# Attention groups reordered: values product at row 6, O products behind rows, low parts of rows ahead of the second keys', first X product one row sooner

**Profile.** One profiled execution on the slowest core, in us unless ns is written; L12 is line 12 of the kernel. 1 busy time (PEld: TensorE's weight loads), 2 busy tenths in 40 slices (PEclk: granted clock), 3 DMA queues, 4 the chain that ended last, 5 costly groups with the idle time before them and its releaser, 6 DMA issues. The chain is left out here.

```text
span 726.6 us, 11775 instructions
## 1 busy us (share of the span) xinstructions
PE 657.1 (90%) x3868; PEld 562.0 (77%) x3868; DVE 480.9 (66%) x1289; ACT 395.0 (54%) x884; POOL 290.7 (40%) x259
## 2 busy tenths in 40 slices
PE   8899977599899999999989999999998997989990
PEld 5678855488798889879879888987987987677870
DVE  6734469666857757767785775776778777854444
ACT  4345424575756747656575674765657554344430
POOL 1265356464354324326435433432643000066325
PEclk9789999799999999999999999999999999999995
DMA  8946541521403213032030321303113000956634
GB/s 296 345 126 148 117 149 48 123 65 32 103 1 73 50 53 72 1 102 56 19 102 2 73 53 49 74 1 102 43 32 73 1 1 28 318 189 175 128 95 144
DMA packets 36747, 66.50 MB, mean 92 GB/s; under 512 B 5904, under 2 KB 17040, under 8 KB 36560
## 3 DMA queue, kind: packets, MB, share of 16 engines
q1 hardware_dynamic: 32176, 53.42, 25.1%
q0 software_dynamic: 4512, 12.33, 7.7%
HBM read 37.68 MB, written 11.27 MB: 67 GB/s over the span
## 5 line engine op out<-in xcount | busy, mean ns | idle before, releaser
L1429 ACT ACTIVATE at_probs<-at_S,at_low 128x128 f32<-128x128 f32 (+7 forms) x128 | 95.3, 745 | 45.6 <-DVE at_low L1557 45.4
L1568 DVE TENSOR_TENSOR at_pt<-at_TR,at_pt 128x512 fp32r<-128x512 f32 (+1 forms) x192 | 100.5, 551 | 23.0 <-ACT at_pt L1438 20.7
L1557 DVE CUSTOM_DVE_ANT_0 at_S<-at_S,st_mask 128x128 f32<-128x128 f32 (+7 forms) x128 | 96.3, 752 | 6.1 <-PE at_S L1668 5.9
L1438 ACT ACTIVATE at_pt<-at_TR 128x512 fp32r<-128x512 f32 (+1 forms) x192 | 87.0, 490 | 22.8 <-PE at_TR L1699 22.2
L1699 PE MATMUL at_TR<-all_consts,at_probs 128*128 128x128 f32 x576 | 84.5, 274 | 13.5 <-DVE at_pt L1568 12.3
L603 POOL DMA_INDIRECT f_rows<-xn_dram,f_sources x62 | 59.6, 962 | 74.0 <-DVE f_sources L818 44.1
L1699 PEld LDWEIGHTS at_TR<-all_consts,at_probs 128*128 128x128 f32 x576 | 66.6, 140 | 23.1 <-issue 17.0
L212 POOL TENSOR_TENSOR st_rot<-st_rot,st_cs 128x512 f32<-128x512 f32 x15 | 19.4, 1290 | 156.1 <-ACT st_x L1452 151.7
L1666 PE MATMUL at_S<-all_qk 128*128 128x512 f32 (+1 forms) x192 | 72.9, 379 | 8.6 <-DVE at_v L1615 8.4
L1390 POOL TENSOR_TENSOR st_rot<-st_rot 128x512 f32<-128x512 f32 x28 | 35.6, 1292 | 80.2 <-ACT st_rot L1471 80.2
L1667 PE MATMUL at_S<-all_qk 128*128 128x512 f32 (+1 forms) x192 | 67.3, 350 | 0.0
(11 more groups left out here) (223 smaller groups left out, 1733.0 us busy)
## 6 DMA issues: line engine op xcount, KB each, us to landing
all_qk<-st_rot SPq DMA_DIRECT2D x120, 128.0 KB, 2.4
un_w_routed<-in_w_ffn SPq DMA_DIRECT2D x16, 768.0 KB, 11.5
y_dram<-f_rows SPq DMA_DIRECT2D x30, 256.0 KB, 2.5
st_raw_qk<-in_w_qk SPq DMA_DIRECT2D x9, 512.0 KB, 3.6
st_raw_vo<-in_w_v SPq DMA_DIRECT2D x8, 256.0 KB, 2.9
st_raw_vo<-in_w_o SPq DMA_DIRECT2D x8, 256.0 KB, 2.9
f_w_raw<-in_w_ffn SPq DMA_DIRECT2D x4, 384.0 KB, 4.1
xn_dram<-f_rows SPq DMA_DIRECT2D x3, 512.0 KB, 8.0
```

Source lines behind the costliest of these rows:

```text
L1429: act.activation(probs_of(i, n), scores_of(i, n), ACT.Exp, bias=low[:, i % 4:i % 4 + 1], scale=-1.0, accum_out=total[:, i % 4:i % 4 + 1]). ...
L1438: act.activation(pt_cells(HI, i // QT, kt0, n, i % QT), TR[:, (BATCH[i] + c) % 2, 0:n, :], ACT.Copy)\
L1557: dve.tensor_tensor_reduce(scores_of(i, n), scores_of(i, n), mask[:, N - n:N], 1.0, 3.0e38, ALU.add, ALU.min, low[:, i % 4:i % 4 + 1]).the ...
L1568: dve.tensor_tensor(pt_cells(LO, i // QT, kt0, n, i % QT), TR[:, (BATCH[i] + c) % 2, 0:n, :], pt_cells(HI, i // QT, kt0, n, i % QT).bitcas ...
```

**Starting point.**

| what | value |
|---|---|
| median of three runs | 727.13 us (727.12 to 728.06) |
| the profiled execution | 728.31 us, its span 726.6 us |
| TensorE (PE) busy | 657.1 us, 90% |
| VectorE (DVE) busy | 480.9 us, 66% |
| ScalarE (ACT) busy | 395.0 us, 54% |
| GpSimd (POOL) busy | 290.7 us, 40% |
| mean granted clock of TensorE | 0.966 |
| longest PE waits from 150 to 590 us, by kind | transposes L1699 on DVE at_pt L1568: 12.1 us in 13 |
| | products L1666 on DVE at_ot L1605: 2.4 us in 7 |

**Computes.**

```python
# x: 1024 tokens x 256 features, after a layer norm; 16 heads, DS = DG = 64, DV = 128
qs, ksem = x @ wq_sem, x @ wk_sem                    # per head 64 columns
qg, kg = _rope(x @ wq_geo), _rope(x @ wk_geo)
v = x @ wv
scores = g * (qs @ ksem.T) / 8 + (1.0 - g) * (qg @ kg.T) / 8
scores = where(causal, scores, NEG_INF)
out = (softmax(scores) @ v) @ wo                     # summed over the heads
```

**Patch.** BESIDE and the four tables of parts get new entries. The values product of the second head's first half, ("PV", 2), moves from step (1, 5) to (1, 6), with ("W", 2, 0) behind that row's transposes; ("W", -1, 0) and ("W", -1, 1) move behind the transposes of rows 2 and 3; the first ("X", 0, 0) goes one row sooner, and ("X", 1, 0) too; ("S", 0, 1) goes to (1, 0). ROWS_FIRST makes VectorE take a step's row ahead of both of its lists; HIGHS_FIRST does the same on ScalarE. Only where the first list holds something does that change an order: at (1, 4) on VectorE, for ("S", 1, 1). ScalarE's rounding of the values weights goes from behind step (1, 4) to behind (1, 6).

```diff
--- before.py
+++ after.py
@@ -1114,31 +1114,33 @@
 
 
 BESIDE = {
-    (0, 0): ([], []),
-    (0, 1): ([("X", 0, 0), ("PV", -1)], [("X", 0, 1)]),
-    (0, 2): ([("V", 0), ("W", -1, 0)], []),
-    (0, 3): ([("V", 1), ("W", -1, 1)], []),
-    (0, 4): ([("V", 2), ("G", 0)], [("V", 3)]),
-    (0, 5): ([("S", 0, 0)], [("PV", 0)]),
-    (0, 6): ([("X", 1, 0)], []),
-    (0, 7): ([("X", 1, 1), ("W", 0, 0)], [("W", 0, 1), ("S", 0, 1)]),
-    (1, 0): ([], []),
-    (1, 1): ([("PV", 1)], []),
-    (1, 2): ([], [("W", 1, 0)]),
-    (1, 3): ([("S", 1, 0)], []),
-    (1, 4): ([("S", 1, 1)], [("G", 1)]),
-    (1, 5): ([("W", 1, 1)], [("PV", 2)]),
-    (1, 6): ([], []),
-    (1, 7): ([("W", 2, 0)], [("W", 2, 1)]),
+    (0, 0): ([('X', 0, 0)], []),
+    (0, 1): ([('PV', -1), ('X', 0, 1)], []),
+    (0, 2): ([('V', 0)], [('W', -1, 0)]),
+    (0, 3): ([], [('V', 1), ('W', -1, 1)]),
+    (0, 4): ([('G', 0), ('V', 2)], []),
+    (0, 5): ([('V', 3), ('S', 0, 0)], [('PV', 0), ('X', 1, 0)]),
+    (0, 6): ([], []),
+    (0, 7): ([('X', 1, 1), ('W', 0, 0)], [('W', 0, 1)]),
+    (1, 0): ([('S', 0, 1)], []),
+    (1, 1): ([('PV', 1)], []),
+    (1, 2): ([], [('W', 1, 0)]),
+    (1, 3): ([('S', 1, 0)], []),
+    (1, 4): ([('S', 1, 1)], [('G', 1)]),
+    (1, 5): ([('W', 1, 1)], []),
+    (1, 6): ([('PV', 2)], [('W', 2, 0)]),
+    (1, 7): ([], [('W', 2, 1)]),
 }
 
 STEPS = [(hh, i) for hh in range(2) for i in range(NT)]
-SCORES_AT = dict(zip(STEPS, [1, 0, 0, 0, 0, 0, 0, 0,  0, 0, 2, 0, 1, 0, 1, 0]))
-LOWS_AT = dict(zip(STEPS, [0, 0, 0, 0, 0, 0, 0, 0,  1, 0, 0, 0, 0, 0, 1, 0]))
-EXPS_AT = dict(zip(STEPS, [3, 1, 1, 3, 2, 2, 2, 2,  1, 3, 3, 2, 3, 2, 0, 3]))
-INVERSE_AT = dict(zip(STEPS, [3, 1, 3, 3, 2, 2, 3, 2,  1, 2, 3, 2, 3, 2, 1, 2]))
-
-O_SPLIT, W_SPLIT = (0, 3), (1, 4)
+SCORES_AT = dict(zip(STEPS, [0, 0, 0, 1, 0, 1, 0, 0, 0, 0, 2, 1, 1, 0, 1, 0]))
+LOWS_AT = dict(zip(STEPS, [0, 0, 0, 0, 0, 1, 0, 0, 1, 0, 0, 0, 0, 0, 0, 3]))
+EXPS_AT = dict(zip(STEPS, [1, 1, 2, 3, 2, 2, 3, 3, 2, 2, 3, 2, 2, 3, 2, 3]))
+INVERSE_AT = dict(zip(STEPS, [3, 2, 3, 3, 3, 2, 3, 2, 2, 3, 3, 3, 3, 2, 3, 3]))
+
+ROWS_FIRST = ((1, 4), (0, 6), (0, 3))
+HIGHS_FIRST = ((1, 2), (1, 7), (0, 3))
+O_SPLIT, W_SPLIT, V_SPLIT = (0, 3), (1, 4), (1, 6)
 
 PRO_CHUNKS = [("X", 0, 0), ("X", 0, 1), ("S", 0, 0), ("S", 1, 0), ("V", 0), ("V", 1),
               ("X", 1, 0), ("X", 1, 1), ("S", 0, 1), ("S", 1, 1)]
@@ -1525,7 +1527,9 @@
                                 exps(tile)
                             if part == 1:
                                 round_transposed(g, hh, i)
-                            elif part < 3:
+                            elif part == 2 and (hh, i) in HIGHS_FIRST:
+                                beside(BESIDE[hh, i][0] + BESIDE[hh, i][1])
+                            elif part == 2 or part == 0 and (hh, i) not in HIGHS_FIRST:
                                 beside(BESIDE[hh, i][part // 2])
                         if (hh, i) == O_SPLIT:
                             after = None if first else chunk_index(g, ("W", -1, 1), first, last) + 1
@@ -1533,6 +1537,7 @@
                         if (hh, i) == W_SPLIT and not last:
                             split(qk_loaded, g + 3, wqk_hi, wqk[:, HI, :], raw_qk[:],
                                   chunk_index(g, ("S", 1, 1), first, last) + 1)
+                        if (hh, i) == V_SPLIT and not last:
                             split(v_loaded, g + 2, wv_hi, wv[:, HI, :], raw_vo[:])
 
             group(0, 0, True, False)
@@ -1640,7 +1645,9 @@
                                 inverse(tile, 1 - par if hh == 1 and i + 2 >= NT else par)
                             if part == 1:
                                 rest_transposed(g, hh, i)
-                            elif part < 3:
+                            elif part == 2 and (hh, i) in ROWS_FIRST:
+                                beside(BESIDE[hh, i][0] + BESIDE[hh, i][1])
+                            elif part == 2 or part == 0 and (hh, i) not in ROWS_FIRST:
                                 beside(BESIDE[hh, i][part // 2])
 
             group(0, 0, True, False)
```

**After the run.** Change in run time: -1.6%.

| | before | changed |
|---|---|---|
| median, us | 727.12 (725.66 to 728.06, 5 runs) | 716.48 (714.87 to 718.22, 5 runs) |
| profiled execution, its span, us | 728.31, 726.6 | 715.88, 714.1 |
| attention: first score product to the last product's start, us | 475.23 | 463.22 |
| one group: from the start of row 7's transposes to the next group's, second head, median of six, us | 60.50 | 58.62 |

The ratio is 0.9844 with a 95% interval of 0.9826 to 0.9862: the change saves 1.6% of the time.

A forecast was written before the change was run, and what follows sets the result against it. TensorE was taken to set the attention's pace. Per group 0.76 + 1.08 + 0.34 - 0.7 = 1.5 us saved, over seven groups 10.4 us, so 727.1 us becomes 716.7 us, range 711.5 to 723.0.

The forecast's parts named there:

- The wait ahead of row 7's transposes: Near the group's end: 1.08 us should go, with the exponential and inverse behind row 6's copies and V's rounding partly moved.
- The wait ahead of row 5's transposes: Near the group's end: 0.76 us should go, with VectorE's row 4 ahead of the second keys' residual.
- The wait ahead of the product with wo: After the values product, now at row 6: 0.34 us becomes some 0.7 us, waiting for the residual of ot.
- The strongest way to the other side: VectorE's work bunches around row 6: waits sum to 2.8 us a group, 0.6 more, 731 us; slower by over 0.2%: 0.09.
- Seven groups to gain from: In the attention: seven groups prefetch a next one and each saves 1.5 us, 10.4 us in all.

The follow-up runs named there:

- The run in which the two were parted: The whole change, with VectorE's addition of the product with wo at step (1, 5) put behind row 5's low part: 719.86 us, ratio 0.9880.

**Why the prediction was right in the time and wrong in two of three terms.**

The prediction was 716.7 us, by 1.5 us less in each of seven groups; measured were 716.5 us, and 1.88 us less in each group by the traces. The forecast time came out right, but of its three terms only one held. Waits are given below as idle time, counted from the modelled end of a matmul, and by starts, which is what a wait costs: 0.16 us more behind a matmul of 256 columns.

The wait ahead of row 7's transposes (1.08 us idle, 1.24 us by starts) was to go, since the next group's first exponential no longer stands ahead of row 6's copies. This held, and that this wait is gone is the main cause of the result, 1.24 of the 1.88 us: with two table entries changed, the exponential behind row 6's copies on ScalarE and the inverse behind row 6's low parts on VectorE, and nothing else, the time ratio was 0.9884 (0.9840 to 0.9929) and a group was 1.10 us shorter. The term's size was about right, 0.16 us too small. The cause was named too narrowly, though. With the whole change and just these two entries put back, the ratio was 0.9855, against 0.9844 for the whole change, and the group 0.11 us longer, and the wait did not come back: the string of hand-overs between ScalarE and VectorE (copy of ot, its residual, lowering, exponential, copies of row 6, low part of row 6) is also shortened by the rest of the change. The trace of that run shows the exponential 0.77 us behind the start of ot's copy, and not 1.65 us, with the lowering ahead of the residual and the rounding of the values weights out of ScalarE's way. Which of these does it, or whether the moved values product has a part in it, was not shown.

The wait ahead of row 5's transposes (0.76 us idle, 0.92 us by starts) was to go for nothing, since the low part of row 4 went ahead of the second keys' residual. This step failed. The wait was taken for the price of an order, and it was the price of a queue. Between the first keys' residual and the low part of row 5, VectorE has no idle time: swapping two pieces there changed which product waits, not how much. With this swap alone the kernel took 728.85 us against 728.73 us, ratio 1.0005 (0.9984 to 1.0027); the 0.92 us had become 0.44 us ahead of the values product and 0.46 us ahead of row 6's transposes. In the changed kernel it is 0.31 and 0.48 us. The term was worth 0.13 us in place of 0.76. It could have been read from the trace of before: VectorE's timeline goes from the second keys' residual at 427.87 us over row 4's low part (429.29), the lowering (430.25) and the addition (431.38) to the end of the low part of row 5 at 433.2 us without one idle bracket.

The wait ahead of the product with wo was to grow from 0.34 to 0.7 us idle, since its residual had less of TensorE's work to hide behind. It fell to 0.20 us (0.50 to 0.36 us by starts), so this step failed too. What it left out is the wait ahead of row 6's transposes, which falls into the same stretch. From the last matmul of the values product to the first of the product with wo it is 2.10 us in both kernels (432.63 to 434.73 us before, 422.95 to 425.05 us with the change), with less work of TensorE in between. So TensorE waits 0.84 us there by starts, as the step had it (0.7 idle is 0.86 by starts), but 0.48 us of that stand ahead of row 6's transposes, and only 0.36 us are left ahead of the product with wo. The rounding of the values weights, 0.64 us on ScalarE ahead of the copy of ot, bears on this as well: with row 4's low part ahead of the keys' residual and nothing else changed the stretch was 2.51 us, and with the exponential and the rounding moved besides, and no product moved, it was 2.11 us, and the product with wo did not wait at all. That kernel had a time ratio of 0.9853 (0.9812 to 0.9895), and a group was 0.36 us shorter than with the exponential moved alone. The rounding was not moved by itself.

So 0.63 us too much in the term for row 5 and 0.50 us too little in the one for the product with wo nearly cancelled. With the 0.16 us more for row 7, 0.08 us less wait at a geometric product, and 0.29 us in small gaps that were not explained, 1.48 us forecast become 1.88 us measured. The right time is in part luck, and no proof of the terms. The moved products, which give the change its name, bring little: three edits to the orders of VectorE and ScalarE, with TensorE's order as before, made a group 1.46 us shorter of 1.88; the second head's other entries, moved products among them, gave 0.27 us more, and the first head's 0.15 us. The last two steps are differences of traces; the timings of these kernels, 717.66, 717.58 and 716.48 us, overlap. The moved products were not tried alone in the kernel before.

The strongest way to the other side, a bunch of VectorE's work around row 6, did not arise in the change, but one run brought about a part of it: with the whole change and the addition of the product with wo put behind the low part of row 5, the 0.48 us wait ahead of row 6's transposes went and the one ahead of the product with wo grew from 0.36 to 1.43 us; the ratio was 0.9880 (0.9855 to 0.9908).

Seven groups to gain from was about right, but the rest of the sum is not what made the time: over seven groups the traces save 13.4 us and not 10.4, the first group gives 0.9 us back and the end of the last one 0.5 us, and the attention is 12.0 us shorter. The medians are 10.6 us apart. The 1.4 us between them lie outside of the attention or in differences from one execution to the next, and stay open.

The waits of the transposes repeat in every group, 0.92 and 1.24 us before, and each is a wait for one of two transpose buffers to be read; the 1.24 us went with the same two buffers, by order alone. The Trainium skill, Perfetto Trace Analysis, section Identifying Performance Opportunities, says of such a gap, which comes back at the same place on the engine that should be full, that it can mean too few buffers in SBUF or PSUM. No run here tried more buffers; what the runs show is that this one did not need them.

**What to carry to other kernels.**

Before a wait is counted as saved by putting one piece of work ahead of another in a queue, look whether the engine of that queue has idle time between there and the next thing that the critical engine needs from it. If it has none, expect the wait only to move (0.92 us into 0.44 and 0.46 us here); if the queue itself stands waiting for another engine in between, as ahead of row 7, the reordering can be a real gain (1.10 us a group for two table entries). Undo a part both from the kernel before and from the changed one: a part that brings more than half of the gain alone can be worth nothing once another has cut the same chain.

**What the runs showed of the hardware that was not expected.**

- The releaser that the profile names can be wrong where two candidates end close together. In the changed kernel the transposes of row 6 (423.90) are put down to ScalarE's exponential, whose sum was read by 423.79; VectorE's low part of row 5, the first piece of a pair that began at 423.07 and takes 0.69 us, ended at 423.76. The run in which the two were parted (transposes at 369.36, exponential until 369.62) decided it. The kernel's text agrees: these transposes wait for the exponential of their own row 6 and for a buffer of row 5 to be read, and the exponential named is row 7's.
- The residual of ot on VectorE took 690 to 693 ns in 30 of its 31 executions before, and 671 ns in the other. The Trainium skill, VectorE: DVE Perf Modes, section The TRN2 errata — SBUF-src ops pay a fixed extra latency per instruction, gives 691 ns for an fp32 tensor_tensor of 512 elements; the trace agrees, with a subtraction and one operand in PSUM.
- The granted clock ahead of the attention had a mean of 0.81 in one profiled execution and 0.87 in the other in the first 40 us, and the attention began 2.2 us apart. A difference of two spans includes this; the group period does not.
